# Sync-queue order, GpSimd weight operations in halves and spread rows of maxima in an eight-core decoder layer

## The chip, the cores and the metric

The kernel runs on the 8 cores of one Trainium2 chip. The batch of 32 sequences is split over the cores, four sequences to a core, and no core talks to another. The metric is the device time of the slowest core in microseconds (us).

## What is computed

One decoder layer on `x` of shape 32 x 128 x 512: a causal self-attention with rotary embedding and 16 heads, a cross-attention over features with 8 heads against `ctx`, and a feed-forward block with ternary weights and 8-bit activations. After each of the three stands a residual and a normalisation.

```python
x = layernorm(x + attn(x, Wq, Wk, Wv, Wo))
# cross-attention, channel by channel: q = x1, k = v = ctx; 8 groups of 16 rows
qk  = einsum('bhdq,bhdl->bhql', qh, kh) / 4
ret = gamma * einsum('bhql,bhdl->bhdq', softmax(qk), vh)
x = layernorm(x + ret)
# feed-forward
wq = clip(round(w / mean(|w|)), -1, 1) * mean(|w|)
h  = layer_norm(gelu(silu(bitlinear(x, w1, b1))), ln_g, ln_b)
x  = layernorm(x + bitlinear(h, w2, b2))
```

## The kernel before

**Stages.** A core treats its four sequences as batches 0 to 3 (`NB` is 4). `self_attention` runs all four first, then `cross_attention`, then `feed_forward`. Each function writes the instructions of the five engines by hand, in the order in which they run, with semaphores between the engines. The order is the order of the code: nothing is scheduled by a planner.

**Cross-attention.** The scores of a batch are made of stacked bfloat16 parts of x1 and ctx (tiles `b_xs`, `b_cs`, loaded from scratch memory by `load_stacks(b, g)`, nine DMAs for each half g of the heads, L871). Two more rows of a stack, the negated maxima, are added to the stack by `store_max(b, g)` (four DMAs, L879). So the maxima of batch b + 1 are computed while batch b is attended. A batch is eight steps n of TensorE (`step`, in `tensor`): four scores (L1162), two units of maxima of the next batch (L1132, two matmuls each), and the products of the step before (L1147). ScalarE takes the exponential of each score (L1010). VectorE reduces each unit of maxima with one `pair_max` (L1056), two to a step. When half of a batch's maxima are there, after step 3 and after step 7, `rows_of_maxima` makes the two rows: a cast to bfloat16 (L1028), a subtraction of what the cast left over (L1030) and a transpose (L1035), one after the other. `neg_done` then lets the sync queue store them. Two buffers of PSUM hold the units, so TensorE may run two units ahead of VectorE.

**SyncE's queue.** SyncE issues its DMAs in the order of its code, and an instruction that waits holds all behind it. Ahead of the cross-attention's own part stand `store_normalised(b)` (three stores of the parts of x1, L202, and one of x1, L213), the contexts and the stacks of batches 0 and 1. `main` of the cross-attention then begins with `weights["of"].load(sp)` (b1 and two identities, L1345 to L1347, which waits until every part of x1 has landed), the context of batch 1 for the values (`load_cT`, L854), and `load_b1_rows` (L1353), which waits for GpSimd's `split_b1`. Only behind these stand `load_stacks(2, 0)` and `store_max(1, 0)`.

**GpSimd.** Its `main` waits until x1 and all parts are in scratch memory, sets three constants (L1363), splits b1 (`split_b1`, L1395 and L1397), copies the values of batch 1 (L970) and then rounds the feed-forward weights: eight pieces of 128 x 2048, w1 first, each with `clip` (L1418) and two operations of `round` (L1427, L1429), all 2048 columns in one instruction. For w1 it also issues the loads of w2 (L1437). The values of batch 2 stand between the two weights, and the values of batch 3 behind them. Then come three loads of vectors (L1357 to L1359) and `early()`: `residual(0)` of the feed-forward, the first operation on the cross-attention's result (L1482, L1484).

**The last batch.** In the steps of batch 3, where no maxima are left, the first tile of the feed-forward is mixed in. On VectorE `reciprocals(1)` (L1062, L1066) and `x2_tile(0)` (L1708 to L1739) stand in step 0, `xq_transposed(0)` in step 2, and `reciprocals(2)` and `x2_tile(1)` in step 4. TensorE transposes the quantised tile (`transpose_x2(0)`, L1889) in step 2, between two scores, and multiplies it with w1 in steps 3 to 6 (L1904). TensorE takes its instructions in order, so the rest of batch 3 stands behind these. `products(3, 0)`, in step 1, needs GpSimd's values of batch 3 (`vT_done`).

## Time and profile before

| | |
|---|---|
| time, median of 3 runs | 296.65 us (295.17 to 307.11) |
| time of the profiled execution | 294.51 us |
| its span on the slowest core (core 0) | 292.7 us |
| spans of cores 0 to 7 | 292.7, 292.4, 291.7, 292.2, 292.6, 286.7, 292.6, 289.7 us |
| busy on core 0 | TensorE 77%, VectorE 71%, GpSimd 63%, ScalarE 63% of the span |

The span runs from the first to the last instruction of a core; the time has 1.8 us more around it. Names in the rows are the tiles of the code with the prefix of their stage (a_ self-attention, b_ cross-attention, c_ feed-forward). The cross-attention's steps fill the span from 120 to 224 us, the rest of the feed-forward runs to the end. PE is TensorE, PEld its weight loads, DVE is VectorE, ACT is ScalarE, POOL is GpSimd and SPq is SyncE's queue. PEclk and clock are the granted TensorE clock as a share of full speed (1.0 is 2.4 GHz, 0.5 is 1.2 GHz).

### The profile page before, as it was taken

How to read it: one execution, taken by the hardware profiler on the slowest of the kernel's cores; microseconds unless marked ns; L12 is line 12 of the kernel's file. 1: busy time of each engine (PE TensorE's matmuls, PEld its weight loads, DVE VectorE, ACT ScalarE, POOL GpSimd, SP SyncE). 2: the span in 40 equal slices, each digit the busy share in tenths (PEclk: the TensorE clock that was granted, in tenths of full speed). 3: DMA queues.
4: the chain of work that ended last, by engine and by line, in shares of the span. 5: the costliest groups of instructions: out<-in, count | busy, mean ns of one | idle time of the engine just before them, and what ended most of it. 6: DMA issues, size and time to landing. Idle time of an engine off the chain costs nothing.

```text
span 292.7 us, 4041 instructions; the slowest of 8 cores (286.7 to 292.7 us)
## 1 busy us (share of the span) xinstructions
PE 226.2 (77%) x1293; PEld 107.1 (37%) x1302; DVE 207.8 (71%) x301; ACT 183.5 (63%) x371; POOL 184.8 (63%) x202
## 2 busy tenths in 40 slices
PE   0465898998994879699689997996997855674881
PEld 0343586876762524222122321321232322232340
DVE  0348176577867999999848899987242669779883
ACT  1253278977679260467547876777488997959410
POOL 5909359457954334041999999996253478684782
PEclk9999599999996895999979999999799767599799
DMA  7998100944845965244489995318541210000012
GB/s 150 256 330 302 39 0 0 262 190 111 327 158 132 327 224 147 90 117 133 110 195 296 211 272 163 95 41 324 155 136 40 78 36 1 1 0 2 0 55 88
DMA packets 19557, 40.96 MB, mean 140 GB/s; under 512 B 5968, under 2 KB 9360, under 8 KB 17872
## 3 DMA queue, kind: packets, MB, share of 16 engines
q1 hardware_dynamic: 18016, 34.16, 38.6%
q0 software_dynamic: 1520, 6.55, 7.6%
q8 instruction: 10, 0.16, 0.2%
q14 instruction: 11, 0.09, 0.1%
HBM read 33.20 MB, written 7.41 MB: 139 GB/s over the span
## 4 chain that ended last, share of the span: by engine, by line
PE 33%; DVE 21%; POOL 13%; DMA 10%; issue 8%; SPq 7%; ACT 6%; POOLq 0%; DVEq 0%; ACTq 0%
PE sums L1147 8%; PE bank L1162 8%; PE wide L1132 6%; DVE b_smax L1043 5%; DMA stage<-in_wvT 4%; DVE b_smax L1056 4%; PE wide L1904 3%; DMA scratch_c_part<-a_c_part 2%; SPq L871 2%; DMA scratch_x_part<-a_x_part 2%; POOL a_q_sin L292 2%; POOL a_q_rot L298 2%; POOL b_prob L1570 1%; PE sums L1942 1%; PE bank L1942 1%
## 5 line engine op out<-in xcount | busy, mean ns | idle before, releaser
L1010 ACT ACTIVATE b_prob<-bank 128x512 f32<-128x512 f32 x128 | 69.0, 600 | 43.7 <-PE bank L1162 43.6
L1056 DVE TENSOR_REDUCE b_smax<-wide 128x2 f32<-128x1024 f32 x48 | 56.4, 1217 | 10.3 <-PE wide L1132 10.2
L1162 PE MATMUL bank<-b_xs,b_cs 98*128 98x512 bf16 x128 | 43.3, 390 | 5.6 <-DMA b_xs<-b_max_rows 3.5
L1147 PE MATMUL sums<-b_prob,b_vT 128*32 128x512 f32 x256 | 35.3, 626 | 0.2 <-ACT b_heads L1001 0.2
L1132 PE MATMUL wide<-b_cs,b_xs 96*128 96x512 bf16 x96 | 29.5, 389 | 3.1 <-DVE b_smax L1056 3.0
L399 ACT ACTIVATE a_prob<-wide,a_neg_max 128x128 f32<-128x128 f32 x64 | 22.6, 408 | 4.7 <-DVE a_neg_max L503 4.7
L619 PE MATMUL bank<-a_w_hi,a_xT_hi 128*128 128x512 f32 x48 | 14.4, 424 | 14.2 <-ACT a_w_hi L360 12.9
L1162 PEld LDWEIGHTS bank<-b_xs,b_cs 98*128 98x128 bf16 x128 | 9.8, 98 | 41.4 <-ACT b_prob L1010 23.0
L1904 PE MATMUL wide<-c_w,c_xqT 128*128 128x512 bf16 x60 | 21.8, 521 | 3.8 <-ACT stage L1651 1.9
L1043 DVE TENSOR_REDUCE b_smax<-bank 128x1 f32<-128x512 f32 x32 | 20.0, 680 | 2.2 <-PE bank L1120 2.2
L292 POOL TENSOR_TENSOR a_q_sin<-a_q_raw,a_sin 128x256 f32<-128x256 f32 x8 | 8.7, 1106 | 18.8 <-ACT a_q_raw L367 18.8
L452 ACT ACTIVATE a_magnitude<-stage 128x1024 bf16<-128x1024 f32 x16 | 16.9, 1059 | 4.2 <-DMA stage<-in_w1T 3.6
L1120 PE MATMUL bank<-b_cs,b_xs 96*128 96x512 bf16 x32 | 14.8, 484 | 4.0 <-DMA b_cs<-scratch_c_part 2.9
L503 DVE TENSOR_REDUCE a_neg_max<-wide 128x4 f32<-128x512 f32 x16 | 10.1, 683 | 9.3 <-PE wide L670 9.2
L1418 POOL TENSOR_SCALAR stage<-stage,w_mean,w_neg_mean 128x2048 f32<-128x2048 f32 x8 | 16.3, 2038 | 0.2
L1427 POOL TENSOR_SCALAR stage<-stage,w_scale 128x2048 f32<-128x2048 f32 x8 | 15.8, 1980 | 0.6
L399 ACT ACTIVATION_READ_ACCUMULATOR a_prob<-wide,a_neg_max 128x1 f32 x64 | 15.9, 248 | 0.0
L511 DVE TENSOR_TENSOR a_prob<-a_prob,a_rden 128x512 f32<-128x512 f32 x16 | 15.3, 957 | 0.6
L1429 POOL TENSOR_SCALAR c_w<-stage 128x2048 bf16<-128x2048 f32 x8 | 15.2, 1905 | 0.7
L619 PEld LDWEIGHTS bank<-a_w_hi,a_xT_hi 128*128 128x128 f32 x48 | 9.2, 201 | 17.0 <-issue 11.5
L1132 PEld LDWEIGHTS wide<-b_cs,b_xs 96*128 96x128 bf16 x96 | 8.9, 99 | 16.6 <-DVE b_smax L1056 6.7
L619 PE MATMUL bank<-a_w_lo,a_xT_hi 128*128 128x512 f32 x48 | 14.0, 415 | 1.4 <-DVE a_w_lo L472 1.4
(191 smaller groups left out, 497.9 us busy)
## 6 DMA issues: line engine op xcount, KB each, us to landing
stage<-in_w2T SPq DMA_DIRECT2D x4, 1024.0 KB, 10.3
stage<-in_w1T SPq DMA_DIRECT2D x4, 1024.0 KB, 8.4
stage<-in_w2T POOLq DMA_DIRECT2D x8, 512.0 KB, 7.7
b_cs<-scratch_c_part SPq DMA_DIRECT2D x48, 64.0 KB, 3.0
scratch_heads<-b_heads SPq DMA_DIRECT2D x8, 256.0 KB, 3.5
scratch_c_part<-a_c_part SPq DMA_DIRECT2D x12, 128.0 KB
scratch_x_part<-a_x_part SPq DMA_DIRECT2D x12, 128.0 KB
b_xs<-scratch_x_part SPq DMA_DIRECT2D x8, 192.0 KB, 3.2
```

The lines of the kernel that those rows point to most:

```text
L399: last = act.activation(prob[:, j, c, :], s_ps[j][:, c * P:(c + 1) * P], ACT.Exp, bias=neg_max[:, j, c:c + 1], accum_out=den[:, j, c:c + 1])
L452: act.activation(magnitude[:, :], w_stage[:, at:at + F // 2], ACT.Abs, accum_out=w_abs[:, m, 2 * c + half:2 * c + half + 1]).then_inc(ffn_ ...
L619: last = pe.matmul(out, *products[n], start=(n == 0), stop=(n == len(products) - 1))
L1010: act.activation(prob[k % 8][:, :], e_ps[bank_of(UNITS * b + k)][:, :], ACT.Exp, scale=0.25).then_inc(exp_done, 1)
L1043: dve.tensor_reduce(smax[g][:, e, j, qc:qc + 1], e_ps[k % BANKS][:, :], AX.X, ALU.max, negate=True).then_inc(max_done, 1)
L1056: dve.tensor_reduce(smax[g][:, :, j, qc], m_ps[u % 2][:, :, :], AX.X, ALU.max, negate=True).then_inc(max_done, 1)
L1132: last = pe.matmul(m_ps[u % 2][:, e, :], *max_operands(b, slot, qc, e), start=True, stop=True)
L1147: last = pe.matmul(av_ps[2 * XD * h:2 * XD * (h + 1), :], vT[b % 2][:, lc, XG * g + h, :], prob[(XG * n + 2 * j + e) % 8][:, :], start=(lc ...
L1162: pe.matmul(e_ps[bank_of(UNITS * b + 2 * u + e)][:, :], cs[p][g][0:ROWS, 2 * e + j, lc * P:(lc + 1) * P], xs[p][g][0:ROWS, 2 * e + j, :], ...
L1418: pool.tensor_scalar(part, part, w_mean[:, m:m + 1], w_neg_mean[:, m:m + 1], ALU.min, ALU.max).then_inc(w_clipped, 1)
L1427: pool.tensor_scalar(part, part, w_scale[:, m:m + 1], ROUND, ALU.mult, ALU.add).then_inc(w_rounded, 1)
L1904: pe.matmul(h_ps[:, n, :], xqT[b % 2][:, c, :], w1[:, c, n * D:(n + 1) * D], start=(c == 0), stop=False)
```

## The change

Three edits, all in the order or the shape of instructions; the arithmetic is the same.

**Sync queue.** `load_stacks(1, 1)` and `load_cT(1)` now stand ahead of `store_max(0, 1)`. `main` begins with `load_stacks(2, 0)` and `store_max(1, 0)`; the loads of b1 and the identities stand behind them, and `load_b1_rows` behind step 1. On GpSimd `split_b1` moves from ahead of the weights to behind the second piece of w1.

**GpSimd.** Each of the 24 weight operations is issued as two instructions of 1024 columns, with one semaphore increment on the second.

**VectorE.** `rows_of_maxima` is cut into `maxima_high`, `maxima_low` and `maxima_rows`. In the steps the cast stands at the end of step 3 or 7, the subtraction behind the first `pair_max` of the next step and the transpose behind its second. The statistics of the last x1, which stood at the end of the self-attention, follow the first `pair_max` of batch 1. The two instructions of `reciprocals(0)` are spread in step 2 of batch 2, and `reciprocals(1)` stands behind `x2_tile(0)`.

```diff
@@ -256,8 +256,9 @@
         load_x(NB - 1)
         load_stacks(1, 0)
         store_normalised(NB - 2)
+        load_stacks(1, 1)
+        load_cT(1)
         store_max(0, 1)
-        load_stacks(1, 1)
         store_normalised(NB - 1)
     def gpsimd(pool, ones, values, prepared):
...
@@ -899,29 +899,26 @@
             sp.dma_start(scratch["rden"][bass.ds(b * P, P), :], rden[:, :]).then_inc(rden_st, 16)
         def step(b):
-            if b > 0:
-                if b + 1 < NB:
-                    load_stacks(b + 1, 1)
-                store_max(b, 1)
-                store_heads(b - 1, 1)
-            if b + 1 < NB:
-                load_cT(b + 1)
+            load_stacks(b + 1, 1)
+            store_max(b, 1)
+            store_heads(b - 1, 1)
+            load_cT(b + 1)
         def next_maxima(b):
             if b + 2 < NB:
                 load_stacks(b + 2, 0)
             store_max(b + 1, 0)
+            if b == 0:
+                weights["of"].load(sp)
             store_heads(b, 0)
             if b > 0:
                 load_den(b - 1)
         def main(load_x2):
             load_heads, load_rden = load_x2
-            weights["of"].load(sp)
-            step(0)
-            weights["of"].load_b1_rows(sp)
             next_maxima(0)
             step(1)
+            weights["of"].load_b1_rows(sp)
             next_maxima(1)
             step(2)
             store_rden(0)
...
@@ -976,7 +973,6 @@
                 pool.wait_ge(sems[n], 16 * PARTS * NB)
             pool.wait_ge(sems["x1_st"], 16 * NB)
             weights["of"].constants(pool)
-            weights["of"].split_b1(pool)
             for b in range(NB - 1):
                 values(b + 1)
                 if b < 2:
@@ -985,6 +981,8 @@
                         if KC * b + c in range(1, KC + 1):
                             weights["of"].load_w2(pool, KC * b + c - 1, 1)
                         weights["of"].round(pool, b, c)
+                        if b == 0 and c == 1:
+                            weights["of"].split_b1(pool)
                 if b == NB - 2:
                     pool.wait_ge(neg_done, 2 * (NB - 1) + 1)
                     weights["of"].vectors(pool)
...
@@ -1060,33 +1069,58 @@
             dve.wait_ge(den_ld, 32 * b + 32)
             dve.reciprocal(rcp[:, :], den[:, :]).then_inc(rden_done, 1)
+
+        def scaled_reciprocals(b):
+
             dve.wait_ge(rden_done, 2 * b + 2)
             if b > 0:
                 dve.wait_ge(rden_st, 16 * b)
             dve.tensor_scalar(rden[:, :], rcp[:, :], gamma[:, 0:1], None, ALU.mult).then_inc(rden_done, 1)
-        def step(b, early, normalise_last):
+        def step(b, n, statistics, norm_x1):
+
+            pair_max(b + 1, 2 * n)
+            if b == 0 and n == 0:
+                statistics()
+                maxima_high(0, 1, maxima(0, UNITS))
+            if n == 0:
+                maxima_low(b, 1)
+            elif n == 4:
+                maxima_low(b + 1, 0)
+            if b == 2 and n == 2:
+                reciprocals(0)
+            pair_max(b + 1, 2 * n + 1)
+            if n == 0:
+                maxima_rows(b, 1)
+            elif n == 4:
+                maxima_rows(b + 1, 0)
+            if b == 0 and n == 0:
+                norm_x1()
+            if b == 2 and n == 2:
+                scaled_reciprocals(0)
+            if n == 3:
+                maxima_high(b + 1, 0, maxima(b + 1, 2 * n + 2))
+            elif n == 7:
+                maxima_high(b + 1, 1, maxima(b + 1, 2 * n + 2))
+
+        def last_batch(early):
+            def both(b):
+                reciprocals(b)
+                scaled_reciprocals(b)
+
+            maxima_low(NB - 1, 1)
+            maxima_rows(NB - 1, 1)
             for n in range(STEPS):
-                if b == 2 and n == 1:
-                    reciprocals(0)
-                if b == NB - 1 and n == 0:
-                    reciprocals(1)
-                if b + 1 < NB:
-                    for j in range(2):
-                        pair_max(b + 1, 2 * n + j)
-                if b == 0 and n == 0:
-                    normalise_last()
-                if n % KC == KC - 1 and b + 1 < NB:
-                    rows_of_maxima(b + 1, n // KC, maxima(b + 1, 2 * n + 2))
-                if b == NB - 1:
-                    early(n, reciprocals)
-
-        def main(early, normalise_last):
+                early(n, both)
+
+        def main(early, last_of_self):
             dve.memset(rcp[:, :], 0.0).then_inc(rden_done, 1)
             dve.wait_ge(rden_done, 1)
             dve.wait_ge(const_ld, 16)
-            for b in range(NB):
-                step(b, early, normalise_last)
+            for b in range(NB - 1):
+                for n in range(STEPS):
+                    step(b, n, *last_of_self)
+            last_batch(early)
             dve.wait_ge(av_done, STEPS * NB)
             dve.wait_ge(heads_st[1], 16 * (NB - 1))
...
@@ -1333,6 +1368,10 @@
     CONSTS = 2
     VECTORS = 3
+    def halves(row):
+
+        return row[:, 0:F // 2], row[:, F // 2:F]
+
     class Weights:
@@ -1415,8 +1454,9 @@
                 pool.wait_ge(w_ld[c], 32)
             elif c == 0:
                 pool.wait_ge(w_scale_done, 1)
-            pool.tensor_scalar(part, part, w_mean[:, m:m + 1], w_neg_mean[:, m:m + 1], ALU.min, ALU.max).then_inc(
-                w_clipped, 1)
+            for half in halves(part):
+                last = pool.tensor_scalar(half, half, w_mean[:, m:m + 1], w_neg_mean[:, m:m + 1], ALU.min, ALU.max)
+            last.then_inc(w_clipped, 1)
         def round(self, pool, m, c):
@@ -1424,9 +1464,13 @@
             dst = (w1 if m == 0 else w2)[:, :, :].rearrange("p a b -> p (a b)")[:, c * F:(c + 1) * F]
             n = KC * m + c
             pool.wait_ge(w_clipped, n + 1)
-            pool.tensor_scalar(part, part, w_scale[:, m:m + 1], ROUND, ALU.mult, ALU.add).then_inc(w_rounded, 1)
+            for half in halves(part):
+                last = pool.tensor_scalar(half, half, w_scale[:, m:m + 1], ROUND, ALU.mult, ALU.add)
+            last.then_inc(w_rounded, 1)
             pool.wait_ge(w_rounded, n + 1)
-            pool.tensor_scalar(dst, part, 1.0, -ROUND, ALU.mult, ALU.add).then_inc(w_done, 1)
+            for half, out_half in zip(halves(part), halves(dst)):
+                last = pool.tensor_scalar(out_half, half, 1.0, -ROUND, ALU.mult, ALU.add)
+            last.then_inc(w_done, 1)
             if m == 0:
                 self.load_w2(pool, c, 0)
@@ -1826,6 +1870,7 @@
             if n == 0:
                 x2_tile(0)
+                reciprocals(1)
             elif n == 2:
                 xq_transposed(0)
             elif n == 4:
```

SyncE's queue between the stores of batch 2's x1 and the stacks of batch 2, as a difference (b_max_rows are the rows of maxima, b_xs and b_cs the stacks, c_b_in and c_b_rows are b1 and its rows, b_cT_in the context for the values):

```order
-L879 DMA b_xs<-b_max_rows 2x16x32 x4
 L871 DMA b_xs<-scratch_x_part 48x2048
 L871 DMA b_xs<-scratch_x_part 32x2048
 L871 DMA b_xs<-scratch_x_part 16x2048
 L871 DMA b_cs<-scratch_c_part 16x2048 x6
+L854 DMA b_cT_in<-in_ctxT 128x512
+L879 DMA b_xs<-b_max_rows 2x16x32 x4
```

```order
-L1345 DMA c_b_in<-in_b 16x128
-L1346 DMA c_ident_b<-in_ident_b 128x128
-L1347 DMA c_ident<-in_ident 128x128
-L854 DMA b_cT_in<-in_ctxT 128x512
-L1353 DMA c_b_rows<-c_b_hi 1x16x128
-L1353 DMA c_b_rows<-c_b_lo 1x16x128
-L1353 DMA c_b_rows<-c_b_hi 1x16x128
```

The stacks and the context of batch 1 moved ahead of the second rows of batch 0, and the seven DMAs of the second piece no longer stand ahead of the stacks and the rows of batch 2's maxima.

GpSimd at the end of the weights and the start of the feed-forward, before and then now (stage holds a piece of the weights, c_w the rounded ones, b_vT the values of batch 3):

```order
L1418 TENSOR_SCALAR stage<-stage,w_mean,w_neg_mean 128x2048
L1427 TENSOR_SCALAR stage<-stage,w_scale 128x2048
L1429 TENSOR_SCALAR c_w<-stage 128x2048
L970 TENSOR_SCALAR b_vT<-b_cT_in 128x32x16
L1357 DMA c_ln_g<-in_ln_g 128x2048
L1358 DMA c_ln_b<-in_ln_b 128x2048
L1359 DMA c_b<-in_b 128x512
L1482 TENSOR_TENSOR c_x<-c_head_rden 128x512
```

```order
L1458 TENSOR_SCALAR stage<-stage,w_mean,w_neg_mean 128x1024 x2
L1468 TENSOR_SCALAR stage<-stage,w_scale 128x1024 x2
L1472 TENSOR_SCALAR c_w<-stage 128x1024 x2
L967 TENSOR_SCALAR b_vT<-b_cT_in 128x32x16
L1396 DMA c_ln_g<-in_ln_g 128x2048
L1397 DMA c_ln_b<-in_ln_b 128x2048
L1398 DMA c_b<-in_b 128x512
L1526 TENSOR_TENSOR c_x<-c_head_rden 128x512
```

Every weight operation is two instructions of half the columns; the order behind them is the same.

VectorE in batch 1, around the rows of the second half of batch 2's maxima, before and then now (b_smax are the reduced maxima, b_max_part their two parts):

```order
L1056 TENSOR_REDUCE b_smax<-wide 128x2 x8
L1028 CAST b_max_part<-b_smax 128x16
L1030 TENSOR_TENSOR b_max_part<-b_smax,b_max_part 128x16
L1035 STREAM_TRANSPOSE b_max_rows<-b_max_part 128x32
L1056 TENSOR_REDUCE b_smax<-wide 128x2 x2
```

```order
L1065 TENSOR_REDUCE b_smax<-wide 128x2 x6
L1029 CAST b_max_part<-b_smax 128x16
L1065 TENSOR_REDUCE b_smax<-wide 128x2
L1034 TENSOR_TENSOR b_max_part<-b_smax,b_max_part 128x16
L1065 TENSOR_REDUCE b_smax<-wide 128x2
L1042 STREAM_TRANSPOSE b_max_rows<-b_max_part 128x32
```

The cast keeps its place behind the eighth reduction; the subtraction and the transpose each moved behind one more reduction.

## Rows read from the trace of the kernel before

**Rows 1.** Chain that ended last, in order of time: start us, us, what

```profile
199.91 0.70 DVE c_up_bn L1708
...
204.59 0.50 DVE c_x_rnd L1739
```

**Rows 2.** Stretches: length, busy us (x) of PE, PEld, DVE, ACT, POOL, clock, DMA, GB/s

```profile
144.00:152.10 8.10, 4.56 (x21) 1.13 (x17) 4.68 (x6) 2.28 (x4) 7.59 (x6) 0.79 0.63 138
...
175.00:183.00 8.00, 6.30 (x33) 1.39 (x32) 7.96 (x9) 5.05 (x9) 7.82 (x5) 1.00 0.60 175
...
202.80:209.00 6.20, 3.87 (x17) 1.03 (x19) 2.16 (x7) 2.35 (x5) 1.64 (x6) 0.78 0.81 272
```

**Rows 3.** Timeline of TensorE: start us, us, instruction [idle before <-releaser]

```profile
147.63 0.61 PE L1162 MATMUL bank<-b_xs,b_cs 98*128 98x512 bf16 x2 [3.54 <-DMA b_xs<-b_max_rows]
...
152.10 0.61 PE L1162 MATMUL bank<-b_xs,b_cs 98*128 98x512 bf16 x2
...
154.94 0.60 PE L1162 MATMUL bank<-b_xs,b_cs 98*128 98x512 bf16 x2
...
205.13 0.40 PE L1889 MATMUL wide<-c_ident_b,c_x_rnd 128*128 128x128 bf16 x4 [2.37 <-DVE c_x_rnd L1739]
...
224.32 0.40 PE L1889 MATMUL bank<-c_ident_b,c_x_rnd 128*128 128x128 bf16 x4
```

**Rows 4.** Timeline of SyncE's queue

```profile
137.45 0.62 SPq L1353 DMA_DIRECT2D c_b_rows<-c_b_hi  x1
...
143.71 2.72 SPq L879 DMA_DIRECT2D b_xs<-b_max_rows  x4
...
202.10 0.40 SPq L899 DMA_DIRECT2D scratch_rden<-b_rden  x1
```

**Rows 5.** Timeline of VectorE

```profile
133.73 0.21 DVE L1035 STREAM_TRANSPOSE b_max_rows<-b_max_part 128x32 bf16<-128x32 bf16 x1
...
172.59 2.17 DVE L1028 CAST b_max_part<-b_smax 128x16 bf16<-128x16 f32 x1
...
218.31 0.49 DVE L1739 TENSOR_SCALAR c_x_rnd<-c_x,c_up_q 128x512 f32<-128x512 f32 x1
```

**Rows 6.** Timeline of GpSimd, around the start and the end of the weights

```profile
135.01 0.10 POOL L1363 MEMSET c_neg_half<- 128x1 f32 x1 [5.21 <-DMA scratch_x<-a_x]
135.04 0.10 POOL L1364 MEMSET c_magic_low<- 128x1 f32 x1
...
136.61 0.29 POOL L1395 TENSOR_SCALAR c_b_hi<-c_b_in 16x128 fp32r<-16x128 f32 x1 [1.45 <-DMA c_b_in<-in_b]
136.98 0.44 POOL L1397 TENSOR_TENSOR c_b_lo<-c_b_in,c_b_hi 16x128 fp32r<-16x128 f32 x1
139.14 0.62 POOL L970 TENSOR_SCALAR b_vT<-b_cT_in 128x512 f32<-128x512 f32 x1 [1.71 <-DMA b_cT_in<-in_ctxT]
139.75 2.04 POOL L1418 TENSOR_SCALAR stage<-stage,w_mean,w_neg_mean 128x2048 f32<-128x2048 f32 x1
...
194.97 0.62 POOL L970 TENSOR_SCALAR b_vT<-b_cT_in 128x512 f32<-128x512 f32 x1
...
197.20 1.28 POOL L1482 TENSOR_TENSOR c_x<-c_head_rden 128x512 f32<-128x512 f32 x1
```

**Rows 7.** Groups by shape, VectorE's reductions: xcount | busy us, mean ns | idle

```profile
L1056 DVE TENSOR_REDUCE b_smax<-wide 128x2 f32<-128x1024 f32 x48 | 56.4, 1217 | 10.3 <-PE wide L1132 10.2
```

**Rows 8.** Groups by shape, GpSimd, the same columns

```profile
L1418 POOL TENSOR_SCALAR stage<-stage,w_mean,w_neg_mean 128x2048 f32<-128x2048 f32 x8 | 16.3, 2038 | 0.2
L1427 POOL TENSOR_SCALAR stage<-stage,w_scale 128x2048 f32<-128x2048 f32 x8 | 15.8, 1980 | 0.6
L1429 POOL TENSOR_SCALAR c_w<-stage 128x2048 bf16<-128x2048 f32 x8 | 15.2, 1905 | 0.7
...
L269 POOL TENSOR_SCALAR a_c_part<-a_c_rest 128x512 bf16<-128x512 f32 x4 | 2.5, 621 | 0.8 <-POOL a_c_rest L304 0.8
```

**Rows 9.** Timeline of GpSimd on core 4

```profile
203.72 0.19 POOL L1491 TENSOR_SCALAR c_up_var<-c_up_mv 128x1 f32<-128x1 f32 x1 [4.19 <-DVE c_up_mv L1711]
```

More of the change, by code:

```diff
@@ L598, in last_steps @@
             residual(b)
-            statistics(b)
         dve.wait_ge(q_hi_done, 1)
@@ L609, in vector @@
         last_steps(NB - 1)
-        return lambda: norm_x1(NB - 1)
+        return lambda: statistics(NB - 1), lambda: norm_x1(NB - 1)
     def tensor(pe, begin, first):
@@ L1044, in first @@
                                   negate=True).then_inc(max_done, 1)
-                if (k + 1) % (UNITS // 2) == 0:
-                    rows_of_maxima(0, g, k + 1)
+                if k + 1 == UNITS // 2:
+                    maxima_high(0, 0, k + 1)
+                    maxima_low(0, 0)
+                    maxima_rows(0, 0)
                 if k == TOTAL_AT + 2:
@@ L1096, in rest @@
             reciprocals(NB - 1)
+            scaled_reciprocals(NB - 1)
         return first, main, rest
```

11 lines of the change are left out of this document (7 added, 4 removed).

## The prediction

> **What bounds the kernel now.** I read the chain that ended last first, then the busy time by stretch, then the timelines of TensorE, SyncE's queue, VectorE and GpSimd in the stretch where the chain leaves TensorE.
>
> In the cross-attention the chain is mostly TensorE's. One of its undisturbed steps takes 2.84 us, from 152.10 to 154.94 [rows 3]. There are three interruptions. At 144 us TensorE waits 3.54 us for the rows of maxima of batch 1 [rows 3]. VectorE had made them at 133.73 + 0.21 us [rows 5], but SyncE stored them only at 143.71, since b1's rows (137.45) and nine DMAs of stacks stood ahead of them [rows 4]. The step behind that wait takes from 147.63 to 152.10, 4.47 us instead of 2.84: in the stretch of 144.0 to 152.1 us the granted clock was 0.79, so part of it ran at 1.2 GHz instead of 2.4 [rows 2, 3]. The second interruption is in batch 2, where TensorE is idle 8.0 - 6.3 = 1.7 us of 8.0 [rows 2]; there VectorE's cast of 16 columns lasted 2.17 us, while GpSimd worked on a piece of weights [rows 5]. The third is at 205.13, in step 2 of batch 3: TensorE waited 2.37 us for the quantised x2 of batch 0 [rows 3], and the chain reaches it through VectorE from 199.91 to 205.09 [rows 1].
>
> That third wait decides this case. TensorE takes its instructions in order, and six and a half steps, then the whole feed-forward, stand behind it. What it waits for begins with GpSimd's residual(0) at 197.20 [rows 6]; the quantised tile is there 7.9 us later, at 205.09. GpSimd itself has no idle time ahead of it worth naming: from 139.75 the eight pieces of weights and the copies run to 194.97, and the three DMA issues to 197.20 [rows 6]. So on core 0 GpSimd, not TensorE, sets when the tail begins. Whatever TensorE gains ahead of batch 3 is waited off at 205 unless GpSimd comes earlier too.
>
> **The change part by part.** The sum is made on the profiled execution: span 292.7, time 294.5 us, which is 2.1 below the median of the runs shown (296.65).
>
> SyncE's order. The rows of batch 1's maxima can now be stored when they are made. They come about one step later than before (the transpose has moved behind a reduction of step 4), so at some 137 us, behind stacks whose nine DMAs wait only for scores and fit ahead of it; the four DMAs need 2.7 us [rows 4], so the rows are there by 142, and TensorE asks at 144. The wait of 3.54 and the slow step of 1.6 go: TensorE is 5.2 us earlier. The stacks of batch 2 land ahead of their use as well. The queue is passed by the context of batch 1 and by the second rows of batch 0, which TensorE asks for only in step 4; nobody waits for b1 or its rows before batch 3.
>
> VectorE's rows. A step has 2.84 - 2 x 1.22 = 0.4 us free on VectorE [rows 7], and TensorE may run two units ahead, which buffers about as much again. A cast that waits for half an operation (about 1 us) and the rest of the rows one step later fit into that. That gives back nearly the 1.7 us of batch 2. At the start, the statistics between the first two reductions cost TensorE about 0.4. TensorE then reaches batch 3 about 5.2 + 1.7 - 0.4 = 6.5 us earlier. If VectorE does not get in between two halves, the cast lasts as long as before and 1.7 of that is lost again, under the same cover.
>
> GpSimd's start. Before, from the constants (135.01) to the first weight operation (139.75) 4.74 us passed, most of it waits for b1 (1.45) and for the context (1.71) [rows 6]. Now the context has landed long ago: 0.2 for the constants and 0.62 for the copy, some 0.85 in all. But the last x1 is normalised about 0.6 us later (the cast, 0.17, the subtraction, 0.17, and the transpose, 0.21, now stand ahead of it), and GpSimd's start hangs on it. The weights begin 4.74 - 0.85 - 0.6 = 3.3 us earlier. split_b1 moves into the weights: from 136.61 to 136.98 + 0.44, 0.8 us [rows 6].
>
> GpSimd's halves. The same kind of operation took 0.621 us for 512 columns and 1.905 for 2048 [rows 8], so 0.836 ns a column and 0.19 us that don't depend on the columns. At the same rate the other two leave 1.980 - 1.712 = 0.27 and 2.038 - 1.712 = 0.33 us [rows 8]. Each half pays this again: 0.19 + 0.27 + 0.33 = 0.79 us a piece, times 8 pieces, 6.3 us. An instruction that waits for nothing began 0.01 us ahead of the recorded end of the one before (139.14 + 0.62 against 139.75) [rows 6], which over 24 halves takes off 0.2: 6.1 us. This operation back to back is not in the trace; the lower bound is three constants set without a wait, which begin 0.03 apart though each is recorded as 0.10 long [rows 6]: 24 x 0.03 = 0.7 us. The upper is 6.3 plus hand-overs to VectorE, 7. I take 6.1, since the copy and weight operation are the same kind of instruction and the constants read nothing.
>
> Sum for GpSimd: -3.3 + 0.8 + 6.1 = +3.6 us. residual(0) begins at 200.8 instead of 197.2, the quantised tile is there at 208.7 instead of 205.1, and TensorE, which now arrives at about 196, waits for the values of batch 3 and then some 8 us for the tile. VectorE has nothing else to do by then.
>
> The Trainium skill, "Perfetto Trace Analysis", section GPSIMD Engine Instruction, advises to time GpSimd by the spacing of starts and not by recorded durations; the spacing of copy and weight operation above (0.61) agrees with the duration (0.62). By that the sum stays as it is.
>
> Clock. Behind the wait at 205.13 the granted clock of the stretch was 0.78 [rows 2], so a slow restart is in the time already. With a wait three times as long I add 0.5, between 0 and one more slow step (1.6).
>
> x2 of batch 1. reciprocals(1) now stands behind x2_tile(0). The store of its result, at 202.10 before [rows 4], comes at about 209, 6.8 us later, and so at the most does the quantised x2 of batch 1: 218.31 + 0.49 + 6.8 = 225.6 [rows 5]. TensorE asks for it at 224.32 + 4.1 = 228.4 [rows 3]. So 2.8 us of cover are left, and it costs nothing.
>
> Total: 294.5 + 3.6 + 0.5 = 298.6 us. Not all cores move alike: on core 4 GpSimd, done with residual(0), waited 4.19 us for VectorE's statistics of it [rows 9], so there the added 3.6 is mostly hidden. Core 0, the slowest, has no such slack.
>
> **The rivals.**
>
> Halves nearly free. If the second half's fixed part runs under the first, the halves cost 0.7: 294.5 - 3.3 + 0.8 + 0.7 + 0.5 = 293.2 us. For it speaks the spacing of the constants, against it that of copy and weight operation. The Trainium skill, "GPSIMD Engine Reference", section Instruction dispatch, says that completion of an instruction does not hold back the next one and that each of the engine's cores goes on when its own share is done; by that rule halves would cost little, as in this rival. The trace bears it out for constants only. Chance 0.20.
>
> GpSimd is not the gate, and the full gain of TensorE shows: 294.5 - 6.5 = 288.0 us. For it: cores such as 4, where VectorE came last before the tile [rows 9]. Against it: core 0, where GpSimd works without a gap up to residual(0). Chance 0.05.
>
> Slower by over 2%: the granted clock. TensorE now does next to nothing between about 196 and 208.7, and it may come back slow for longer. A slow step costs 4.47 - 2.84 = 1.6 us [rows 3]. With two more slow steps than the 0.5 allowed, the time is 298.6 + 3.3 = 301.9. It passes 2% (300.4) from a little more than one. For it: the waits at 144 and 205 are each followed by a stretch at 0.79 and 0.78 [rows 2]. Against it: the wait of 3.54 us was longer than that of 2.37, and its stretch was no slower. Chance 0.12.
>
> **How the numbers follow.** The forecast has 0.60, the rivals 0.20, 0.05 and 0.12; 0.03 is left for what I haven't seen. Predicted is 298.6. The range runs from 291 (free halves, and a little beyond) to 302 (the bound of 7 us and the longer slow clock). About 2% is what a measurement of this kernel can tell from no change. Faster by over 2% is the second rival, 0.05; slower by over 2% the third, 0.12; within 2% the rest, 0.83.
>
> **What would show it.** Right: no wait for rows of maxima at the start of batch 1; the first weight operation some 3.3 us earlier; a half of 1.05 to 1.18 us, and the pieces of weights ending later than 194.97 all the same, near 198.5; TensorE in step 2 of batch 3 idle for 8 us and more until the quantised x2; the tail as before. Wrong: halves that begin well before the one ahead has ended; residual(0) before 197; TensorE's last long wait in batch 3 shorter than before; or a wait for the quantised x2 of batch 1, near 228 us, which would mean that the moved reciprocals have no cover.

## The result and the profile after

The changed kernel takes 301.0 us (median, 299.2 to 302.3), the kernel before 296.5 on the same chip. The ratio is 1.015, with a 95% interval of 1.011 to 1.020: slower by 1.1 to 2.0%. Predicted were 298.6 us, in a range of 291 to 302.

The profiled execution took 301.21 us. The span and granted clock of its cores:

```profile
core 0: 292.6 us, clock 0.904
core 1: 294.2 us, clock 0.917
core 2: 297.5 us, clock 0.900
core 3: 299.2 us, clock 0.892
...
core 7: 295.0 us, clock 0.899
```

The mean span over the cores went from 291.3 to 294.6 us, the longest from 292.7 to 299.2. The rows shown below are of core 0, as those of before, so that they can be laid beside them. Core 0 itself got no slower (292.7 and 292.6 us): its GpSimd began 2.2 us earlier this time. On core 3, now the slowest, GpSimd sets its constants 2.5 us later than before (135.14, then 137.62), and TensorE comes to the quantised x2 5.4 us later (205.20, then 210.64):

```profile
137.62 0.10 POOL L1402 MEMSET c_neg_half<- 128x1 f32 x1 [5.76 <-DMA scratch_x<-a_x]
```

```profile
210.64 0.61 PE L1934 MATMUL wide<-c_ident_b,c_x_rnd 128*128 128x128 bf16 x4 [6.04 <-DVE c_x_rnd L1783]
```

GpSimd around the start of the weights and where batch 2 begins, start us and us; these answer to [rows 6]:

```profile
132.78 0.10 POOL L1402 MEMSET c_neg_half<- 128x1 f32 x1 [5.16 <-DMA scratch_x<-a_x]
...
133.15 0.62 POOL L967 TENSOR_SCALAR b_vT<-b_cT_in 128x512 f32<-128x512 f32 x1 [0.22 <-POOL c_neg_low L1404]
133.76 2.36 POOL L1458 TENSOR_SCALAR stage<-stage,w_mean,w_neg_mean 128x1024 f32<-128x1024 f32 x2
136.22 2.21 POOL L1468 TENSOR_SCALAR stage<-stage,w_scale 128x1024 f32<-128x1024 f32 x2
138.52 2.06 POOL L1472 TENSOR_SCALAR c_w<-stage 128x1024 bf16<-128x1024 f32 x2
...
167.15 0.63 POOL L967 TENSOR_SCALAR b_vT<-b_cT_in 128x512 f32<-128x512 f32 x1
167.76 2.35 POOL L1458 TENSOR_SCALAR stage<-stage,w_mean,w_neg_mean 128x1024 f32<-128x1024 f32 x2
170.07 0.57 POOL L1481 DMA_DIRECT2D stage<-in_w2T  x1
170.69 2.21 POOL L1468 TENSOR_SCALAR stage<-stage,w_scale 128x1024 f32<-128x1024 f32 x2
```

From the constants to the first weight operation it is now 0.98 us, not 4.74 [rows 6]. Two halves (x2) follow each other without a pause and last 2.35, 2.21 and 2.06 us, where the whole operations took 2.04, 1.98 and 1.91 [rows 8]. The groups by shape of GpSimd give the same for all (xcount, busy us, mean ns of one, idle us):

```profile
L1458 POOL TENSOR_SCALAR stage<-stage,w_mean,w_neg_mean 128x1024 f32<-128x1024 f32 x16 | 18.8, 1180 | 0.1
L1468 POOL TENSOR_SCALAR stage<-stage,w_scale 128x1024 f32<-128x1024 f32 x16 | 17.7, 1116 | 0.6
L1472 POOL TENSOR_SCALAR c_w<-stage 128x1024 bf16<-128x1024 f32 x16 | 16.5, 1044 | 0.7
```

VectorE in batch 1, beside the GpSimd rows of 167 to 173 us above; it answers to the cast of [rows 5]:

```profile
167.49 2.65 DVE L1029 CAST b_max_part<-b_smax 128x16 bf16<-128x16 f32 x1
170.06 1.21 DVE L1065 TENSOR_REDUCE b_smax<-wide 128x2 f32<-128x1024 f32 x1
171.19 1.73 DVE L1034 TENSOR_TENSOR b_max_part<-b_smax,b_max_part 128x16 bf16<-128x16 f32 x1
```

The cast (16 columns, 0.17 us where nothing holds it) ends at 170.14, with GpSimd's second half (167.76 + 2.35 = 170.11): it did not get in between the halves. It had begun during the copy of the values (167.15 to 167.78), so it waited for three GpSimd instructions in a row. What the two engines wait for each other over, an access to SBUF that they share, is called the port below. The subtraction, now one reduction later, then waits again, until 172.92, the end of both halves of the next operation (170.69 + 2.21 = 172.90). SyncE's rows of batch 1 are issued at once, which answers to [rows 4], and TensorE (second fence) goes through 144 without a wait, which answers to [rows 3]:

```profile
136.25 2.67 SPq L879 DMA_DIRECT2D b_xs<-b_max_rows  x4
```

```profile
144.03 0.60 PE L1167 MATMUL wide<-b_cs,b_xs 96*128 96x512 bf16 x2
...
205.85 0.61 PE L1934 MATMUL wide<-c_ident_b,c_x_rnd 128*128 128x128 bf16 x4 [5.73 <-DVE c_x_rnd L1783]
...
224.70 0.40 PE L1934 MATMUL bank<-c_ident_b,c_x_rnd 128*128 128x128 bf16 x4
```

The gain is all given back at 205.85: 5.73 us of waiting for the quantised x2, where it was 2.37. The chain that ended last passes there through GpSimd; start us, us, what:

```profile
191.13 2.21 POOL stage L1468 x2
193.42 2.06 POOL c_w L1472 x2
195.48 0.58 POOL b_vT L967
...
197.67 1.29 POOL c_x L1526
```

One table serves for all that follows. Each value is the mean over the eight cores of one profiled execution; a, b and c are TensorE's idle time from 128 to 215 us that ended with a reduced maximum (b_smax), with rows of maxima landed, and with the first tile of the quantised x2. "x2 at" is when TensorE begins to transpose it, "rest" is from there to the end of the span. The kernels below the second are told in the next section.

```
kernel                         time    ratio [95%]            weights   a    b    c   x2 at  rest
before                         296.5                           55.2    1.4  4.0  2.3  204.5  86.8
changed                        301.0   1.015 [1.011, 1.020]    61.7    3.7  0.4  6.0  207.1  87.5
halves, joined                 300.1   1.012 [1.008, 1.017]    61.7    1.2  0.1  7.2  207.7  87.8
whole, separated               299.5   1.015 [1.011, 1.019]    55.9    6.3  3.3  0.2  208.7  85.9
whole, joined                  292.5   0.981 [0.971, 0.992]    56.0    1.6  0.6  3.8  200.5  87.2
halves with a stop between     302.9   1.019 [1.010, 1.028]    64.5    0.9  0.2  6.8  208.7  87.7
whole, separated, late vectors 303.9   1.030 [1.026, 1.033]    55.9    6.0  0.0  0.7  205.5  93.7
whole, joined, late vectors    298.2   1.011 [1.005, 1.016]    56.0    2.0  0.1  2.1  200.4  92.9
sync order, late vectors       295.0   0.995 [0.991, 0.999]    56.0    3.0  0.0  2.0  200.2  89.6
the same, late piece too       296.1   0.996 [0.990, 1.002]    49.9    3.2  0.0  1.2  200.8  90.2
```

"Weights" is from the first weight operation to the copy of the values of batch 3 (split_b1, 0.8 us, is in all but the first). The kernel before took 295.9 us beside the other eight, which ran on another chip than the changed one, so times are compared across the two by their ratios. The rest is 86 to 88 us in every kernel with early vectors: what decides there is when x2 comes. In the four experiments that come first most executions, of the kernel before too (306.8 us), ran with one die (four of the cores) or both at a lower granted clock, so of these I use only the traces, the lowest time, and the mean span of the cores whose clock was above 0.885, called undisturbed.

### The profile page after: what moved, and what is told of

Same layout as the page of the kernel before. It is cut to its first block, busy times and chain, and to the rows that moved or that the text cites. A ratio compares the mean times of both kernels' runs of the same rounds, so it can differ in the third digit from the quotient of the medians.

```text
span 299.2 us, 4073 instructions; the slowest of 8 cores (291.4 to 299.2 us)
## 1 busy us (share of the span) xinstructions
PE 228.2 (76%) x1302; PEld 108.3 (36%) x1302; DVE 211.2 (71%) x301; ACT 183.8 (61%) x371; POOL 188.7 (63%) x226
## 4 chain that ended last, share of the span: by engine, by line
POOL 34%; PE 19%; DMA 17%; DVE 9%; SPq 8%; issue 7%; ACT 4%; POOLq 0%; DVEq 0%
POOL stage L1458 6%; POOL stage L1468 6%; POOL c_w L1472 6%; DMA stage<-in_wvT 4%; DMA stage<-in_w1T 4%; PE sums L1987 3%; PE wide L1949 3%; SPq L871 3%; DMA scratch_c_part<-a_c_part 3%; PE sums L1182 3%; SPq L202 2%; PE bank L1197 2%; DVE b_smax L1050 2%; DMA scratch_x_part<-a_x_part 2%; POOL a_q_sin L293 2%
## 5 line engine op out<-in xcount | busy, mean ns | idle before, releaser
L1197 PE MATMUL bank<-b_xs,b_cs 98*128 98x512 bf16 x128 | 43.9, 396 | 1.9 <-DVE b_smax L1050 1.4
L619 PE MATMUL bank<-a_w_hi,a_xT_hi 128*128 128x512 f32 x48 | 15.2, 443 | 11.4 <-ACT a_w_hi L361 10.5
L1949 PE MATMUL wide<-c_w,c_xqT 128*128 128x512 bf16 x64 | 19.4, 463 | 3.3 <-ACT stage L1695 1.9
L1458 POOL TENSOR_SCALAR stage<-stage,w_mean,w_neg_mean 128x1024 f32<-128x1024 f32 x16 | 18.8, 1178 | 0.1
L1468 POOL TENSOR_SCALAR stage<-stage,w_scale 128x1024 f32<-128x1024 f32 x16 | 17.6, 1113 | 0.6
L1472 POOL TENSOR_SCALAR c_w<-stage 128x1024 bf16<-128x1024 f32 x16 | 16.5, 1045 | 0.7
L1155 PE MATMUL bank<-b_cs,b_xs 96*128 96x512 bf16 x32 | 13.7, 448 | 4.1 <-DMA b_cs<-scratch_c_part 2.8
```

The lines of the kernel that those rows point to most:

```text
L619: last = pe.matmul(out, *products[n], start=(n == 0), stop=(n == len(products) - 1))
L1197: pe.matmul(e_ps[bank_of(UNITS * b + 2 * u + e)][:, :], cs[p][g][0:ROWS, 2 * e + j, lc * P:(lc + 1) * P], xs[p][g][0:ROWS, 2 * e + j, :], ...
L1458: last = pool.tensor_scalar(half, half, w_mean[:, m:m + 1], w_neg_mean[:, m:m + 1], ALU.min, ALU.max)
L1468: last = pool.tensor_scalar(half, half, w_scale[:, m:m + 1], ROUND, ALU.mult, ALU.add)
L1472: last = pool.tensor_scalar(out_half, half, 1.0, -ROUND, ALU.mult, ALU.add)
L1949: pe.matmul(h_ps[:, n, :], xqT[b % 2][:, c, :], w1[:, c, n * D:(n + 1) * D], start=(c == 0), stop=False)
```

## The experiments

**The four parts apart.** The names: *whole* operations, or *halves*; the subtraction *separated* from the cast by a reduction, as changed, or *joined* to it, as before. The first kernel takes the halves out of the changed one (the two operations of `round`, not shown, likewise).

```diff
-            for half in halves(part):
-                last = pool.tensor_scalar(half, half, w_mean[:, m:m + 1], w_neg_mean[:, m:m + 1], ALU.min, ALU.max)
-            last.then_inc(w_clipped, 1)
+            pool.tensor_scalar(part, part, w_mean[:, m:m + 1], w_neg_mean[:, m:m + 1], ALU.min, ALU.max).then_inc(
+                w_clipped, 1)
```

> The changed kernel with GpSimd's 24 weight operations in one instruction of 2048 columns each again; the sync queue and VectorE stay changed. Theory A (GpSimd is the gate of the last batch, and the halves cost some 6.4 us there): the weights take 55.3 + 0.8 us instead of 61.7, residual(0) and the quantised x2 of batch 0 come 5.6 to 6.4 us earlier than in the changed kernel, TensorE's wait for them in step 2 of batch 3 shrinks from about 6 us to 1 or 2, and the time is 295 us (294 to 296), 0.98 of the changed kernel and about 1% under the kernel before. Rival B (the moved queue or the spread rows cost the time, the halves nothing): it stays at 300 to 302 us. Rival C (a longer slow clock behind the long wait costs over 2 us of it): it falls below 293 us.

Measured: 296.9 us at the lowest of 12 executions, 291.0 us for an undisturbed core, against 290.1 for the kernel before. GpSimd's weights fell to 55.9 us, yet little came of it. On cores 4 and 5 the quantised x2 was ready at 202.9 and 204.8, but TensorE came for it only at 208.9 and 210.7. A wait of 5.44 and 4.28 us for rows of maxima stood in batch 3, where nothing had been expected. This is the run that opened the question.

The second puts the halves alone into the kernel before (the same lines the other way round).

> The kernel before with nothing but the halves. Theory A: the weights take 61.6 us instead of 55.2, the quantised x2 of batch 0 comes up to 6.4 us later on cores where GpSimd was the gate (and some 3 us later where it had 3 us to spare), time 301 to 303 us. The casts of VectorE get shorter (at most about 1.2 us instead of 2.2), which is waited off. Rival B (halves cost nothing, or give back what the cast waited): 295 to 297 us.

Measured: weights of 60.9 us on the mean, 5.7 more than before, and 295.8 us for an undisturbed core, 5.7 more. Halves cost their full fixed part. The whole time, 301.2 us at the lowest, decides nothing here, since the kernel before had 300.8 at its lowest beside it.

The third puts the sync queue's order and the moved split_b1 alone into the kernel before (the hunks of the change in `step`, `next_maxima`, `main` and the two loads).

> The kernel before with the sync queue's new order and split_b1 moved, full operations, rows of maxima in one go. Theory A: no wait for rows of maxima at the start of batch 1 (3.5 us and a slow step before), GpSimd's weights begin about 3.9 us earlier and end 3.1 earlier; time 293.5 us (292.5 to 295), the gain of GpSimd, not TensorE's 5.2. Rival (TensorE is the gate after all): 291 us or less.

Measured: 0.99 us from the constants to the first weight operation, 292.8 us at the lowest, and 286.5 for an undisturbed core, 3.6 less than before. The part is a gain of the size expected.

The fourth puts VectorE's part alone in.

> The kernel before with only VectorE's rows of maxima spread, the statistics and the reciprocals moved. Theory A: VectorE no longer holds TensorE up in batch 2 (1.7 us), but that is waited off in batch 3; the last x1 is normalised some 0.6 us later, which moves GpSimd's start; time 296.5 to 297.5 us. Rival (VectorE's part gives its own gain): 295 us or less. A second rival (the later rows of batch 1 or the moved reciprocals cost): over 298 us.

Measured: 309.8 us at the lowest, and 296.9 for an undisturbed core, 6.8 more than before, though this mean is over 8 spans only, against 70 of the kernel before. So VectorE's rows, said to be free or a small gain, cost about as much as the halves.

**Why VectorE's part costs.** On all eight cores of that run TensorE waited 3.5 to 5.2 us for rows of maxima late in the cross-attention. Two causes offered themselves: GpSimd asks for 2.3 MB of vectors just then, or VectorE makes the rows too late. The code ties the two together: `pool.wait_ge(neg_done, 2 * (NB - 1) + 1)` stands right before the vectors and waits for the first rows of batch 3, so a GpSimd that is done early asks for the vectors right behind these rows, 0.27 us on all eight cores here, whenever they come. The next kernel is the first experiment (whole, separated) with the vectors moved.

```diff
-                    weights["of"].vectors(pool)
                     early()
...
             up_scale(0)
+            weights.vectors(pool)
             x2_tile(1)
```

> The changed kernel with GpSimd's weight operations whole again, and with the 2.3 MB of vectors (c_ln_g, c_ln_b, c_b) asked for 8 us later, behind GpSimd's small operations on the first tile of x2. In the run with whole operations alone, undisturbed cores had TensorE waiting 4.3 to 5.4 us at the start of batch 3 for rows of maxima while these vectors were landing. Theory A (the vectors' transfers delay the rows of batch 3): that wait falls under 1 us, TensorE reaches the transposes of x2 about 5 us sooner, and the kernel takes 291 to 293 us against 296.5 before. Rival B (the rows are made too late by VectorE, whose casts and subtractions wait for the port): the wait stays at 3 us or more, and the time stays at 295 to 298.

Measured: the wait in batch 3 was gone on all eight cores, as theory A said; but 303.9 us, 11 over the upper end of what it gave. Theory A had the mechanism right and its price wrong, since the vectors now meet the next customer. On core 2, GpSimd:

```profile
206.58 0.63 POOL L1391 DMA_DIRECT2D c_ln_g<-in_ln_g  x1
...
223.67 1.27 POOL L1516 TENSOR_TENSOR c_x<-c_head_rden 128x512 f32<-128x512 f32 x1 [15.38 <-DMA c_head_rden<-scratch_rden]
```

and TensorE on the same core:

```profile
205.89 0.40 PE L1925 MATMUL wide<-c_ident_b,c_x_rnd 128*128 128x128 bf16 x4 [0.70 <-DVE c_x_rnd L1774]
231.61 0.58 PE L1925 MATMUL bank<-c_ident_b,c_x_rnd 128*128 128x128 bf16 x4 [8.10 <-DVE c_x_rnd L1774]
```

GpSimd waited 15.38 us for the inputs of the second tile of x2 (12.6 to 15.4 over the cores, 7.8 to 9.3 in the same kernel with early vectors, told below), and TensorE 8.10 us for that tile, for which it doesn't wait in any kernel with early vectors of the table. The rest is 93.7 us instead of 86 to 88.

> The kernel before with the new order on the sync queue and split_b1 inside the weights (292.8 us undisturbed, when run alone) and the same delay of the vectors. Theory A: VectorE's rows stand as before, GpSimd starts 3.9 us sooner, and no row meets the vectors; 291 to 293 us, 0 to 1.5 under the same kernel with early vectors. Rival B: the vectors never mattered with VectorE's old order: 292.8, the same within 0.5.

This kernel is the third experiment with the same two lines moved. Measured: 295.0 us, ratio 0.995, interval 0.991 to 0.999. Neither theory: it lost what it should have kept, by the same later wait (rest 89.6).

The next moves a piece of the second weights as well:

```diff
-                    for c in range(KC):
+                    for c in range(KC - 1 if b == 1 else KC):
...
             weights.vectors(pool)
+            for c in range(KC - 1, KC):
+                weights.clip(pool, 1, c)
+                weights.round(pool, 1, c)
             x2_tile(1)
```

> As the run before it in this call, and the last piece of the second weights (5.9 us of GpSimd's work) moved behind the residual and the small operations of the first tile of x2. Theory A (GpSimd's chain to the quantised x2 is what TensorE waits for): the quantised x2 is there 5 to 6 us sooner, TensorE no longer waits for it in step 2 of batch 3, and 1 to 4 us come off: 289 to 291. Rival B (TensorE's own rate sets the end): nothing, 292 to 293. Rival C: the late piece delays the second tile of x2, and the time goes up to 295 to 297.

Measured: 296.1, ratio 0.996, interval 0.990 to 1.002: no gain, as rival B has it. The number alone would fit rival C as well, but the kernel without the late piece took 295.0, within the intervals, and TensorE's wait for the second tile was 2.7 us on the mean against 2.2. GpSimd began its residual 5.1 us earlier (185.8 against 191.0), but x2 came no sooner (200.8 against 200.2), since VectorE takes the statistics of it only behind its own last rows of maxima and `reciprocals(1)`. Here GpSimd isn't the gate of x2 on any core; in the kernel before it VectorE came last on four cores, by 2.5 us, and on the other four it ended within 0.05 us of GpSimd's residual.

**The subtraction.** From the whole, separated kernel with late vectors, only this is changed (and the same for the second rows):

```diff
             elif n == 4:
-                maxima_low(b + 1, 0)
...
             if n == 3:
                 maxima_high(b + 1, 0, maxima(b + 1, 2 * n + 2))
+                maxima_low(b + 1, 0)
```

> As the first run of this call, with the subtraction put straight behind the cast again, the row's transpose a step later as in the changed kernel. Theory A (on its own the subtraction waits for GpSimd's port a second time, 1.0 to 1.7 us each in the run with whole operations): the subtractions take 0.2 us again, TensorE's waits for b_smax fall by 2 to 4 us over batches 0 to 2, and the kernel is 1 to 2 us faster than the first run of this call. Rival B (the second wait is hidden, or both together make the same stall in one place): the same within 0.5 us.

Measured: 298.2 against 303.9 us, 5.7 less; theory A with a price three times its upper end. Of 64 subtractions 4 lasted over 0.4 us, against 37 of 64; TensorE's idle time for b_smax fell from 6.0 to 2.0 us.

**The two costs crossed.** The last kernels have all combinations of the two, with the vectors where the change has them. First the halves out, again:

> The changed kernel with GpSimd's weight operations whole, a second time. Theory A (two costs of VectorE's spread rows: the subtraction waits for the port on its own, and the rows of batch 3, so late, meet the 2.3 MB of vectors that the earlier GpSimd asks for): TensorE waits 3 to 5 us at the start of batch 3 for rows of maxima, and 296.5 to 300 us. Rival B (only the halves cost anything): 293 to 295.

Measured: 299.5 us, theory A. The rows it rests on are of core 3; VectorE, SyncE's queue, GpSimd, TensorE:

```profile
187.32 1.72 DVE L1029 CAST b_max_part<-b_smax 128x16 bf16<-128x16 f32 x1
...
190.08 1.01 DVE L1034 TENSOR_TENSOR b_max_part<-b_smax,b_max_part 128x16 bf16<-128x16 f32 x1
```

```profile
192.37 2.68 SPq L879 DMA_DIRECT2D b_xs<-b_max_rows  x4
```

```profile
193.59 0.58 POOL L1392 DMA_DIRECT2D c_ln_g<-in_ln_g  x1
194.17 0.53 POOL L1393 DMA_DIRECT2D c_ln_b<-in_ln_b  x1
```

```profile
206.29 1.91 PE L1197 MATMUL bank<-b_xs,b_cs 98*128 98x512 bf16 x4 [6.51 <-DMA b_xs<-b_max_rows]
...
213.31 0.39 PE L1925 MATMUL wide<-c_ident_b,c_x_rnd 128*128 128x128 bf16 x4
```

The four transfers of rows, 2 KB each, are asked for from 192.37 on, the vectors 1.2 us behind. TensorE gets its rows only for 206.29. On six cores the vectors followed 0.3 to 1.2 us behind the rows, and TensorE waited 1.7 to 6.5 us; on cores 0 and 7 they followed 3.3 us behind, and it didn't wait. The four take 2.68 us to ask for, so in the first case the vectors' requests fall between theirs, in the second behind them all. VectorE's rows come late in this kernel because of the port (asked for at 190.7 on the mean, against 183.6 with the subtraction joined, where the vectors follow 6 to 8 us behind), and that brings them next to the vectors.

> The changed kernel with its halves, the subtraction put straight behind the cast. Theory A (with the halves GpSimd's chain sets the arrival of the quantised x2, and TensorE has 5 to 7 us of waiting there to give away): 300 to 301.5 us, as the changed kernel, with TensorE's wait in step 2 of batch 3 grown by 2 to 3 us. Rival B (VectorE's waits for the port are on the path in this kernel too): 297 to 299.

Measured: 300.1 us, 0.9 under the changed kernel (on another chip), ratio 1.012 against 1.015, with intervals that overlap. Theory A: a went from 3.7 to 1.2, and c from 6.0 to 7.2, less than the 2 to 3 us given.

> Both taken back: whole operations on GpSimd, and the subtraction straight behind the cast; the sync queue's new order, split_b1 inside the weights, the transposes a step later and the moved statistics stay, and the vectors are asked for as in the changed kernel. Theory A (the halves and the separated subtraction are what costs, the sync order is what gains): 292 to 294 us, with no wait over 1.5 us at the start of batch 3. Rival B (the later transpose alone is enough to meet the vectors): a wait of 3 us or more there and 295 to 298.

Measured: 292.5 us, ratio 0.981, interval 0.971 to 0.992; theory A. It is the fastest of the kernels in the table, 3.5 us faster than the kernel before. Its mean span over four executions was 3.1 us shorter than that of the kernel before (287.4 against 290.5), where the sync order alone gave 3.6; so its gain is no more than that of the sync order, and what is left of VectorE's part adds nothing that shows here. On core 3 (TensorE) the wait for x2 is left:

```profile
202.58 0.61 PE L1923 MATMUL wide<-c_ident_b,c_x_rnd 128*128 128x128 bf16 x4 [4.58 <-DVE c_x_rnd L1772]
```

**Can VectorE get in between halves?** The changed kernel with a stop, shown for the clip; `round` has it too:

```diff
+            pool.tensor_scalar(first, first, w_mean[:, m:m + 1], w_neg_mean[:, m:m + 1], ALU.min, ALU.max).then_inc(
+                w_half, 1)
+            pool.wait_ge(w_half, 3 * n + 1)
+            pool.tensor_scalar(second, second, w_mean[:, m:m + 1], w_neg_mean[:, m:m + 1], ALU.min, ALU.max).then_inc(
+                w_clipped, 1)
```

> The changed kernel with a wait on a semaphore between the two halves of each weight operation, as stands already between one operation and the next. Theory A (VectorE gets the port where GpSimd stops between instructions, and two halves that run back to back offer no such place): no cast or subtraction lasts over 1.3 us, where the changed kernel has them up to 2.6, TensorE's waits for b_smax fall by 2 to 4 us, GpSimd's weights take 1 to 3 us longer, and the time is 301 to 304, as GpSimd is the gate. Rival B (the halves are let in between already): the same casts and the same waits as the changed kernel.

Measured: 302.9 us and theory A but for its bound. Of 64 casts none lasted over 1.3 us (11 of 64 in the changed kernel, up to 2.66), of 64 subtractions 5 did (10 of 64), up to 1.60. GpSimd and then VectorE on core 3:

```profile
157.51 1.11 POOL L1475 TENSOR_SCALAR stage<-stage,w_scale 128x1024 f32<-128x1024 f32 x1
158.71 1.04 POOL L1478 TENSOR_SCALAR c_w<-stage 128x1024 bf16<-128x1024 f32 x1
159.84 1.04 POOL L1480 TENSOR_SCALAR c_w<-stage 128x1024 bf16<-128x1024 f32 x1
...
170.37 0.63 POOL L967 TENSOR_SCALAR b_vT<-b_cT_in 128x512 f32<-128x512 f32 x1
170.99 1.18 POOL L1460 TENSOR_SCALAR stage<-stage,w_mean,w_neg_mean 128x1024 f32<-128x1024 f32 x1
```

```profile
158.96 0.82 DVE L1034 TENSOR_TENSOR b_max_part<-b_smax,b_max_part 128x16 bf16<-128x16 f32 x1
...
170.62 1.58 DVE L1034 TENSOR_TENSOR b_max_part<-b_smax,b_max_part 128x16 bf16<-128x16 f32 x1
```

The first subtraction ends at 159.78, where one half ends (158.71 + 1.04 = 159.75), the second at 172.20, where the copy and the half that runs straight behind it end (172.17): where GpSimd doesn't stop, VectorE waits for two. The 24 stops cost 64.5 - 61.7 = 2.8 us, 0.12 each.

## Why the prediction was right, and where it was not

The time fell into the range and on the side forecast, but 2.4 us above the point. Most of this is the base: the sum starts from a profiled execution of 294.5 us, 2.0 below the median of the kernel before (296.5). As a difference the forecast was +4.1 us, and measured were +4.5. The 2% line of the prediction (300.4) has the same base; from the median it is 302.4. And the two bounds named for the upper end of the range add up to 302.8, not 302. So the mechanism that the forecast rests on was right, GpSimd's added work behind an earlier start, while one step was wrong and cost nothing here only because it was covered.

*The wait at the start of batch 1.* As said: gone on all cores, with the slow step behind it (granted clock from 144 to 152 us 1.00 on seven cores, 0.89 on core 5, where TensorE waited for a reduced maximum). What is left, 1.0 and 1.8 us near 168 on cores 0 and 1, is small.

*The gate.* As said, x2 decides, and TensorE waits it out: 6.0 us on the mean instead of 2.3. With the subtraction joined a fell by 2.5 us, c grew by 1.2, and the ratio stayed the same within its interval, which is what a cover looks like. I had expected some 8 us; TensorE came later than thought, for the reason below.

*GpSimd's start.* Forecast 3.3 us earlier, by the lead from constants to weights less 0.6. The lead shrank by 3.9 (4.90 to 0.99, mean of the cores); the constants themselves began 1.0 later on the mean. Net 3.0. Where the constants begin differs by 5 to 8 us over the cores of one execution, in every kernel of the table, so the 1.0 may be chance; the 0.6 forecast isn't confirmed by it.

*The halves.* Forecast 6.1, measured 5.7 (61.7 - 0.8 - 55.2; the same in the kernel with halves alone). The rival that they are nearly free is refuted. The Trainium skill, "GPSIMD Engine Reference", section Instruction dispatch, lets the next instruction start before all of GpSimd's cores are done. For an operation of 1,024 columns the trace shows nothing gained by that: two take 2.35 us in a row, twice the mean of one (1.18), where the whole one took 2.04.

*VectorE's casts.* This step failed. I wrote that "a cast that waits for half an operation (about 1 us) and the rest of the rows one step later fit into" VectorE's free time and the two units that TensorE may run ahead. The run with a stop between the halves shows that VectorE gets the port where GpSimd stops, and two halves back to back offer no such place. And the separated subtraction pays a wait of its own: behind the cast it used the opening that the cast had waited for (2 of 64 over 0.4 us before), alone it waits for the next (29 of 64). With whole operations and the two joined, no pair of 64 had both over 0.4 us; separated, 32 had. TensorE's waits for b_smax grew by 2.3 us instead of falling by 1.7. I had named the first half of this as harmless under the cover, and so it was, but the second half I had not seen: without the cover it costs 7.0 us (299.5 against 292.5), part of it by the meeting with the vectors. The Trainium skill, "SBUF — State Buffer", section Who interferes with whom, says that the two engines share a port pair as an exclusive lock, and that a VectorE operation with two inputs in SBUF contends with a GpSimd operation that reads SBUF. The trace agrees: the subtraction (two inputs) of the fence above ends at 172.92, with GpSimd's instructions at 172.90, and it waited for two where they ran back to back. That rule spoke against separating the subtraction, and I did not weigh it.

*The sum.* residual(0) begins 3.5 us later on the mean of the cores (195.4 to 198.9): -3.0 + 0.8 + 5.7 = 3.5, where 3.6 was forecast. x2 is 2.6 us later (204.5 to 207.1), less, since on cores 1, 4, 5 and 7 VectorE had come last before, as I had read on core 4 [rows 9]; from the statistics on, the chain to x2 took 0.3 us more (5.45 instead of 5.16), for a reason that stays open. On core 0, for which the signs were given, the weights end at 195.48 and residual(0) begins at 197.67, not near 198.5 and 200.8, since its constants came 2.2 us sooner than before. The mean span grew by 3.3, but the longest by 6.5: before, all but core 5 and core 7 ended within 1.0 us of each other; after, the ends lie 7.8 us apart (291.4 to 299.2), in the order of the constants' start almost (130.34 on the first core to end, 137.62 on the last; correlation 0.95, before 0.80). That is one execution of each kernel. That a single gate alone spreads the ends isn't borne out: in ten executions of halves, joined, which has the same gate, the longest span stood 1.8 to 3.7 us above the mean of the cores, and in eleven of the kernel before 1.8 to 4.1; it was 1.4 in the profiled one that the sum starts from. The kernel with halves, joined, where the separated subtraction plays no part, took 4.2 us more than the kernel before beside it (300.1 and 295.9), with +4.1 forecast.

*The clock.* The mean granted clock was 0.907 before and 0.904 after. The rival of a longer slow clock (301.9) came nearest in time, but by the base, and its mechanism wasn't seen: the rest behind x2 took 87.5 us, 0.7 more than before, near the 0.5 allowed.

*The moved reciprocals.* Free, as said, but on core 0 with less cover than the 2.8 us forecast: the second tile was ready at 224.09, and TensorE asked at 224.70; on the other cores the cover was 2.3 to 3.9 us. With the vectors late it was gone.

*The parts aren't additive.* From the whole, joined kernel at 292.5, the halves alone add 7.6 us and the separation alone 7.0. Both add some 8: by its ratio the changed kernel would have taken 300.5 beside them. Each fills the time in which the other would be hidden.

## What to carry to other kernels

Split an operation on GpSimd only if the engine has time for the fixed part (5.7 us for 24 splits here, 0.24 each), and only with a stop between the parts if the aim is to let VectorE in. Keep VectorE's operations that need GpSimd's port next to each other: with whole operations on GpSimd a pair together waited once, and apart each could wait. And before a gain is spent, ask what the engine that comes sooner will send: here the vectors' transfers were harmless where they followed the rows of maxima by 3.3 us or more. Last, add a forecast to the median of several executions, or state it as a difference: here the base put a larger error into the time than any term of the sum.

## What the runs showed of the hardware that was not expected

- A VectorE cast or subtraction in SBUF waited for up to three GpSimd instructions that ran back to back (a copy and two halves: a cast of 2.65 us, and with the halves joined a subtraction of 3.27), never over 1.3 us for a cast where a semaphore wait stood between the halves.
- A semaphore wait between two GpSimd instructions cost 0.12 us.
- Four transfers of 2 KB on SyncE's queue, asked for up to 1.2 us ahead of 2.3 MB on GpSimd's, kept TensorE waiting until these were nearly done (asked for from 192.4 to 195.1, used at 206.3 on core 3, where the last of the vectors landed 11.5 us behind its request at 194.7); 3.3 us ahead, TensorE never waited for them. That the vectors were the cause is shown by the kernel that moves them; by which queueing they hold the rows back stays open.
